# Causal mask of the wide score rows added by VectorE inside its maximum, instead of by a product on TensorE

## The chip, the cores and the metric

The kernel runs on one core of a Trainium2 chip. The metric is the device time of one execution in microseconds (us); the figure given for a kernel is the median of several executions. A profile is one further execution, recorded by the hardware profiler; its times are counted from the first instruction of the span.

## What is computed

Causal self-attention with 16 heads of 16 columns on two sequences of 512 tokens, a residual with layer norm, then a mixture of 8 experts with one shared expert, again with a residual and a layer norm. The change lies in the attention alone:

```python
qkv = jnp.einsum('bsh,oh->bso', x, Wqkv) + bqkv
...
scores = jnp.einsum('bhqd,bhkd->bhqk', q, k) * scale
causal = jnp.triu(jnp.ones((S, S), dtype=bool), k=1)
scores = jnp.where(causal, -jnp.inf, scores)
attn = jax.nn.softmax(scores, axis=-1)
out = jnp.einsum('bhqk,bhkd->bhqd', attn, v)
```

## The kernel before

Scores are computed twice. A first pass (`m_scores`) has queries on the partitions and is there only for the softmax's row maximum; it needs the causal mask, since a masked key must not win the maximum. A second pass (`st_scores`) has keys on the partitions, subtracts that maximum as two further rows of the product, goes through the exponential on ScalarE (`exps`), is masked by GpSimd (`causal`), and is multiplied with V (`pv`).

The 16 heads of each of two sequences go in groups of four, so there are 8 groups. Every engine has its own program, written out in order by hand, and engines meet at semaphores. The first pass runs three groups ahead of the second (`LAG = 3`): step s does the first pass of group s and the second pass of group s - 3.

The first pass of a group fills 11 PSUM banks, called m0 to m10 here, in the order of `m_plan`: m0 to m3 are one head each of query tile 3, whose row of keys is 512 wide; m4 to m7 are one head each of query tile 2, 384 wide; m8 and m9 are two heads each of tile 1 (256 wide); m10 is four heads of tile 0 (128 wide). Each bank is filled by TensorE with one float32r product per head, and then a bf16 product of the identity (`ident_b`) with `mask` adds -1e30 above the diagonal of the last 128 columns of each head. VectorE's `maxima` reduces the bank to one column per head of `rmax`.

There are only two such banks (`m_ps[n % 2]`): TensorE may fill bank n when VectorE has reduced bank n - 2 (`m_reduced`). VectorE takes its instructions strictly in order, and among the maxima stand other things: copies of the projections in steps 0 to 2 (`prepare`: `qk_lo`, `k_odd`, `q_op`), the low half of the transposed maxima (`max_lo`, between m2 and m3), and `normalise` (a reciprocal and a product, between m8 and m9, from step 4 on). In steps 0 to 2 TensorE does the projections' selections between the banks; in steps 3 to 7 the second pass stands between them, in the order st0, m0, m1, pv (key tiles 1, 3), max_transpose, m2, st1, pv (2), m3, m4, st2, pv (0), m5, m6, st3, m7, output transposes (none in step 3), m8, st4, m9, m10.

At the start GpSimd writes constants, among them `sel`, `mask`, `ident_b` and `v_sb`'s ones, while VectorE applies the first layer norm (L802) and ScalarE and VectorE copy the transposed weights.

Of the kernel before, what the change touches and what calls it, by code (L numbers as in the profile page):

```python
# [16 lines left out]
ALU = mybir.AluOpType  # L17
# [4 lines left out]
BF16 = mybir.dt.bfloat16  # L22
# [3 lines left out]
P = 128  # L26
NEG = -1e30
# [33 lines left out]
def build_block(nc, x, Wqkv, bqkv, Wout, bout, router_w, w_gate_up, w_down, shared_gate_up, shared_down, out):  # L61
    NB, S, D = x.shape
    H, HD = 16, 16
    NT = NB * S // P
    TB = S // P
    KC = D // P
    E, _, F2 = w_gate_up.shape
    F = F2 // 2
    FC = F // P
# [6 lines left out]
    with ctx:  # L76
        def sem(name):
            return ctx.enter_context(nc.semaphore(name))
# [5 lines left out]
        def at(name, shape, dt, offset):  # L84
            return nc.alloc_sbuf_tensor_at(name, shape, dt, offset=BASE + offset)
# [12 lines left out]
        q_op = [at(f"q_op{b}", [P, 8, S], F32R, (32 + 32 * b) * KB) for b in range(NB)]  # L98

        k_op = [[at(f"k_even{b}", [P, 8, S], F32R, (48 + 32 * b) * KB),  # L100
                 at(f"k_odd{b}", [P, 8, S], F32R, (188, 16)[b] * KB)] for b in range(NB)]
# [42 lines left out]
        def little(name, shape, dt, size):  # L144
            t = at(name, shape, dt, small[0])
            n = size
            for k in shape[1:]:
                n *= k
            small[0] += (n + 31) // 32 * 32
            return t  # L150

        ident = little("ident", [P, P], F32, 4)
        ident_b = little("ident_b", [P, P], BF16, 2)
        mask = little("mask", [P, P], BF16, 2)
        mT_hi = little("mT_hi", [16, P], F32R, 4)
        mT_lo = little("mT_lo", [16, P], F32R, 4)
        bqk = little("bqk", [P, 4], F32, 4)
# [9 lines left out]
        rmax = little("rmax", [P, 2, 16], F32, 4)  # L167
# [33 lines left out]
        m_ps = [ps[:, 4 + i, :] for i in range(2)]  # L201
# [28 lines left out]
        m_filled = sem("m_filled")  # L230
        m_reduced = sem("m_reduced")
# [103 lines left out]
        def m_plan():  # L335

            return [([0], 3), ([1], 3), ([2], 3), ([3], 3), ([0], 2), ([1], 2), ([2], 2), ([3], 2),
                    ([0, 2], 1), ([1, 3], 1), ([0, 2, 1, 3], 0)]

        def st_plan(u):  # L340

            if u < 2:
                return [(2 * u + i, 0, i, 0) for i in range(2)]
            if u < 4:
                return [(2 * (u - 2) + i, kt, i, c) for i in range(2) for kt, c in ((3, 0), (1, P))]
            return [(2 * i + k, 2, i, 256 * k) for i in range(2) for k in range(2)]

        def pt_place(j, kt):

            for u in range(5):  # L350
                for j2, kt2, i, c in st_plan(u):
                    if (j2, kt2) == (j, kt):
                        return u, 512 * i + c
# [94 lines left out]
        def _(pool):  # L448
            steps = 0

            def step(ins):
                nonlocal steps
                steps += 1
                ins.then_inc(pool_step, 1)
# [31 lines left out]
            for m, part in ((0, 0), (0, 2), (1, 1), (2, 0), (2, 1), (3, 2)):  # L486
# [2 lines left out]
                                        base=0, pattern=[[-16, 8], [-1, 16]], channel_multiplier=1))  # L489
            step(pool.affine_select(out=ident_b[:, :], in_=ident_b[:, :], compare_op=ALU.not_equal, fill=1.0,  # L490
                                    base=0, pattern=[[-1, P]], channel_multiplier=1))
            step(pool.affine_select(out=mask[:, :], in_=mask[:, :], compare_op=ALU.is_ge, fill=NEG,
                                    base=0, pattern=[[-1, P]], channel_multiplier=1))
            step(pool.affine_select(out=k_rows[:, 0:1], in_=k_rows[:, 0:1], compare_op=ALU.is_ge, fill=0.0,
                                    base=63, pattern=[[0, 1]], channel_multiplier=-1))
# [279 lines left out]
        def _(dve):  # L775
# [91 lines left out]
            def maxima(g, banks):  # L867
                for i in banks:
                    heads, qt = m_plan()[i]
                    n = M_BANKS * g + i  # L870
                    w = P * (qt + 1)
                    dve.wait_ge(m_filled, n + 1)
                    if g >= 2:
                        dve.wait_ge(mT_filled, g - 1)
                    c = 4 * MT_ORDER[heads[0]] + qt
                    dve.tensor_reduce(rmax[:, g % 2, c:c + 4 * (len(heads) - 1) + 1:4],  # L876
                                      m_ps[n % 2][:, 0:w * len(heads)].rearrange("p (h c) -> p h c", c=w),
                                      AX.X, ALU.max).then_inc(m_reduced, 1)
# [295 lines left out]
        def _(pe):  # L1174
            def mm(o, lhsT, rhs, start, stop):
                return pe.matmul(o, lhsT, rhs, start=start, stop=stop)  # L1176
# [22 lines left out]
            for w in range(3):  # L1199
                bank = enter_prep(f"W{w}")  # L1200
                for i in range(4):
                    kc, r = divmod(4 * w + i, 6)
                    last = pe.transpose(bank[:, P * i:P * i + P], wqkv_raw[:, r, kc * P:kc * P + P], ident[:, :])
                last.then_inc(prep_filled, 1)
            bank = enter_prep("WO")
            for i in range(4):
                kc, r = divmod(i, 2)
                last = pe.transpose(bank[:, P * i:P * i + P], wout_raw[:, r, kc * P:kc * P + P], ident[:, :])
            last.then_inc(prep_filled, 1)
            bank = enter_prep("RW")  # L1210
            for kc in range(KC):
                last = pe.transpose(bank[:, E * kc:E * kc + E], rw_sb[0:E, kc * P:kc * P + P], ident[0:E, 0:E])
            last = pe.transpose(bank[:, KC * E:KC * E + 4], bqk_raw[0:4, :], ident[0:4, 0:4])
# [44 lines left out]
            def prepared(name):  # L1258

                pe.wait_ge(prep_act, prep.emptied(name, "A"))  # L1260
                pe.wait_ge(prep_dve, prep.emptied(name, "D"))


            def m_scores(g, banks):

                b, gi = divmod(g, NG)
                if banks[0] == 0:
                    prepared(f"SK{b}{2 * gi + 1}")
                for i in banks:
                    heads, qt = m_plan()[i]  # L1270
                    n = M_BANKS * g + i
                    if n >= 2:
                        pe.wait_ge(m_reduced, n - 1)
                    w = P * (qt + 1)
                    for k, j in enumerate(heads):
                        pair = 2 * gi + j // 2
                        mm(m_ps[n % 2][:, w * k:w * k + w], q_op[b][:, pair, qt * P:qt * P + P],
                           k_op[b][j % 2][:, pair, 0:w], k == 0, False)
                    diagonal = m_ps[n % 2][:, 0:w * len(heads)].rearrange("p (h c) -> p h c", c=w)[:, :, w - P:w]
                    mm(diagonal, ident_b[:, :], mask[:, :].unsqueeze(1).to_broadcast([P, len(heads), P]), False, True).then_inc(m_filled, 1)  # L1280

            def max_transpose(g):
                pe.wait_ge(m_reduced, M_BANKS * (g + 1))
# [4 lines left out]
            def st_scores(g, u):  # L1288

                b, gi = divmod(g, NG)  # L1290
                n = 5 * g + u
                if u == 0:
                    pe.wait_ge(max_placed, 64 * (g + 1))
                if n == 0:
                    prepared(LAST_PREP)
                if n >= 2:
                    pe.wait_ge(exp_done, n - 1)
                opened = set()
                plan = st_plan(u)
                for k, (j, kt, i, c) in enumerate(plan):  # L1300
                    pair = 2 * gi + j // 2
                    w = S - kt * P
                    closes = all(i2 != i for _, _, i2, _ in plan[k + 1:])
                    last = mm(st_ps[n % 2][:, i, c:c + w], k_op[b][j % 2][:, pair, kt * P:kt * P + P],
                              q_op[b][:, pair, kt * P:S], i not in opened, closes)
                    opened.add(i)
                last.then_inc(st_filled, 1)
# [72 lines left out]
            for s in range(LAG, GROUPS + LAG + 1):  # L1380
# [4 lines left out]
                if on_m:  # L1385
                    m_scores(m, (0, 1))
# [170 lines left out]
```

## Time and profile before

| | |
|---|---|
| time, median of 3 runs | 303.11 us (302.74 to 303.68) |
| span of the profiled execution | 301.9 us, 4628 instructions |
| TensorE matmuls (PE) | 256.9 us busy, 85%, x1545 |
| VectorE (DVE) | 205.8 us busy, 68%, x421 |
| ScalarE (ACT) | 159.8 us busy, 53%, x236 |
| GpSimd (POOL) | 105.3 us busy, 35%, x157 |

The profiled execution has no time of its own beside the span, so 1.2 us lies between its span and the median of the runs. Shares of busy time are averages over stages with different limits. Matmuls are pipelined and their ends are modelled, so what a matmul costs is read from the distance between the starts of neighbours, and not from its duration. TensorE's matmul and weight-load rows are apart (PE and PEld).

### The profile page before, as it was taken

To read this page: it belongs to the slowest core of one execution; us is meant where nothing else is said; L and a number is where in the kernel's file an instruction comes from. 1 tells how busy PE (TensorE), PEld (TensorE's weight loads), DVE (VectorE), ACT (ScalarE), POOL (GpSimd) and SP (SyncE) were. 2 spreads that over 40 slices of the span, in tenths; PEclk is the share of its full clock that TensorE was granted. 3 is DMA by queue.
4 is the path that set the end of the run, shared out by engine and by line. 5 is a ranking of instruction groups with operands and counts; after the bars stand their busy time and mean duration, and the time that the engine had idled before them with its cause. 6 is when DMAs were issued, how large, how long until landed. Compare 5 with 4: busy or idle time off the path is not lost.

```text
span 301.9 us, 4628 instructions
## 1 busy us (share of the span) xinstructions
PE 256.9 (85%) x1545; PEld 196.1 (65%) x1545; DVE 205.8 (68%) x421; ACT 159.8 (53%) x236; POOL 105.3 (35%) x157
## 2 busy tenths in 40 slices
PE   0669899987999999998889799945879999999940
PEld 0559667654665665674678697844758888888830
DVE  2885766786666775568657828633649999999840
ACT  1313488877565565778461554461645757475400
POOL 1920000001322232335411100724626767676762
PEclk9959999999999999999799989995999999999996
DMA  7899991000744728000196300456213323232100
GB/s 244 185 83 134 134 259 44 4 3 1 257 143 167 279 48 323 3 2 0 12 350 198 115 25 2 171 108 211 103 53 92 109 70 117 66 104 70 53 25 0
DMA packets 20095, 32.97 MB, mean 109 GB/s; under 512 B 1880, under 2 KB 12904, under 8 KB 20072
## 3 DMA queue, kind: packets, MB, share of 16 engines
q1 hardware_dynamic: 17104, 27.28, 34.2%
q0 software_dynamic: 1744, 4.20, 4.5%
q10 hardware_dynamic: 1224, 1.19, 1.2%
q8 instruction: 13, 0.21, 0.3%
q14 instruction: 10, 0.08, 0.1%
HBM read 22.43 MB, written 11.02 MB: 111 GB/s over the span
## 4 chain that ended last, share of the span: by engine, by line
PE 54%; DVE 18%; POOL 9%; DMA 6%; issue 6%; ACT 5%; DVEq 0%; ACTq 0%; POOLq 0%
PE ps L1176 45%; PE ps L1318 5%; POOL rstd L473 4%; POOL xs_dram L547 2%; DVE row_sb L802 2%; DMA xs_dram<-row_sb,pos_u 2%; DVE wsl_lo L1143 2%; DMA row_sb<-L_attn_x 2%; DMA ysh_dram<-ysh_sb,pos_u 1%; DVE stats L792 1%; PE ps L1328 1%; DVE h_sb L1106 1%; PE ps L1345 1%; POOL out L565 1%; ACT pT L619 1%
## 5 line engine op out<-in xcount | busy, mean ns | idle before, releaser
L876 DVE TENSOR_REDUCE rmax<-ps 128x1 f32<-128x512 f32 (+3 forms) x88 | 54.1, 638 | 20.5 <-PE ps L1176 18.5
L519 POOL TENSOR_SCALAR_AFFINE_SELECT pT<-pT 128x512 f32<-128x512 f32 (+1 forms) x40 | 22.0, 552 | 104.5 <-ACT pT L619 104.5
L619 ACT ACTIVATE pT<-ps 128x1024 f32<-128x1024 f32 x40 | 40.7, 1026 | 26.5 <-PE ps L1176 26.5
L1143 DVE TENSOR_TENSOR wsl_lo<-wgu_sb,wsl_hi 128x1024 fp32r<-128x1024 f32 x30 | 37.9, 1270 | 2.6 <-ACT wsl_hi L742 2.6
L473 POOL TENSOR_TENSOR rstd<-var_e,mhalf 128x1 f32<-128x1 f32 (+1 forms) x21 | 26.7, 1271 | 34.6 <-DVE var_e L798 26.6
L646 ACT ACTIVATE silu_sb<-ps 128x512 f32<-128x512 f32 x23 | 13.7, 597 | 43.3 <-PE ps L1176 43.3
L1176 PE MATMUL ps<-wsl_hi,xinT_hi 128*128 128x512 f32 x60 | 28.0, 467 | 4.1 <-DVE xinT_lo L1136 3.2
L742 ACT ACTIVATE wsl_hi<-wgu_sb 128x1024 fp32r x30 | 30.3, 1065 | 1.5 <-issue 1.5
L1176 PE MATMUL ps<-wdn_sb,rhT 128*128 x120 | 28.4, 380 | 0.9 <-ACT rhT L646 0.9
L1176 PEld LDWEIGHTS ps<-wdn_sb,rhT 128*128 128x128 f32 x120 | 22.6, 189 | 4.7 <-issue 1.2
L1318 PE MATMUL ps<-pT,v_sb 128*32 128x512 f32 (+3 forms) x256 | 22.0, 441 | 2.7 <-POOL pT L519 2.3
L1176 PE MATMUL ps<-wsl_hi,xinT_lo 128*128 128x512 f32 x60 | 24.1, 402 | 0.0
L1176 PE MATMUL ps<-wsl_lo,xinT_hi 128*128 128x512 f32 x60 | 23.9, 398 | 0.0
L1176 PE MATMUL ps<-q_op,k_even 128*128 128x128 f32 (+2 forms) x64 | 22.2, 393 | 1.4 <-issue 1.1
L1176 PE MATMUL ps<-mask,ident_b 128*128 128x128 bf16 (+2 forms) x88 | 22.4, 254 | 0.0
L1176 PE MATMUL ps<-k_even,q_op 128*128 128x512 f32 (+3 forms) x64 | 20.6, 363 | 1.6 <-DVE rmax L876 1.6
L565 POOL DMA_INDIRECT out<-ysl,dest_u x15 | 17.6, 1175 | 12.2 <-POOL ysl L563 12.2
L1176 PE MATMUL ps<-k_odd,q_op 128*128 128x512 f32 (+3 forms) x64 | 19.7, 349 | 0.5 <-DVE rmax L876 0.5
L1176 PE MATMUL ps<-q_op,k_odd 128*128 128x128 f32 (+2 forms) x64 | 18.3, 331 | 0.0
L1176 PEld LDWEIGHTS ps<-k_odd,q_op 128*128 128x128 f32 x64 | 11.1, 188 | 8.7 <-DVE rmax L876 6.9
L1176 PEld LDWEIGHTS ps<-wsl_hi,xinT_hi 128*128 128x128 f32 x60 | 11.7, 195 | 7.0 <-issue 2.7
L1176 PEld LDWEIGHTS ps<-mask,ident_b 128*128 128x128 bf16 x88 | 8.4, 96 | 11.0 <-issue 6.6
(174 smaller groups left out, 610.7 us busy)
## 6 DMA issues: line engine op xcount, KB each, us to landing
wgu_sb<-L_ffn_w_gate_up SPq DMA_DIRECT2D x8, 1024.0 KB, 6.1
wdn_sb<-L_ffn_w_down SPq DMA_DIRECT2D x8, 512.0 KB, 7.7
xs_dram<-zero_sb SPq DMA_DIRECT2D x1, 3847.5 KB, 33.8
xin<-xs_dram SPq DMA_DIRECT2D x15, 256.5 KB, 2.8
ysh_dram<-zero_sb SPq DMA_DIRECT2D x1, 1920.0 KB, 38.2
ysh_in<-ysh_dram SPq DMA_DIRECT2D x15, 128.0 KB, 2.2
row_sb<-L_attn_x SPq DMA_DIRECT2D x2, 512.0 KB, 6.4
sgu_raw<-L_ffn_shared_gate_up SPq DMA_DIRECT2D x1, 1024.0 KB, 5.0
```

Of the source, the lines that this page charges most:

```text
L473: pool.tensor_tensor(rstd[:, tiles], var_e[:, tiles], mhalf[:, tiles], ALU.pow).then_inc(rstd_ready, 1)
L519: pool.affine_select(out=view, in_=view, compare_op=ALU.is_ge, fill=0.0, base=0, pattern=pattern, channel_multiplier=-1).then_inc(causal_d ...
L547: pool.indirect_dma_start(xs_dram, bass.IndirectOffsetOnAxis(pos_u[:, t:t + 1], 0), row_sb[:, t, :], None).then_inc(scattered, 16)
L565: pool.indirect_dma_start(out_rows, bass.IndirectOffsetOnAxis(dest_u[:, s:s + 1], 0), ysl[:, s % 4, :], None, bounds_check=NT * P - 1, oob ...
L619: act.activation(pT[:, u, :], st_ps[n % 2].rearrange("p i c -> p (i c)"), ACT.Exp, scale=SCALE) \
L646: return act.activation(out_ap, in_ap, func).then_inc(post_act, 1)
L742: act.activation(wsl_hi[s % 2][:, :, F * half:F * half + F], owned_half(e, half), ACT.Copy) \
L802: return dve.tensor_scalar(dst[:, t, :], src[:, t, :], mv[:, t, 0:1], rstd[:, t:t + 1], ALU.subtract, ALU.mult)
L876: dve.tensor_reduce(rmax[:, g % 2, c:c + 4 * (len(heads) - 1) + 1:4], m_ps[n % 2][:, 0:w * len(heads)].rearrange("p (h c) -> p h c", c=w), ...
L1143: dve.tensor_tensor(wsl_lo[s % 2][:, :, cols], owned_half(e, half), wsl_hi[s % 2][:, :, cols].bitcast(F32), ALU.subtract).then_inc(wsl_lo_ ...
L1176: return pe.matmul(o, lhsT, rhs, start=start, stop=stop)
L1318: last = pe.matmul(o_ps[32 * j:32 * j + 32, kt * P:S], v_sb[:, TB * b + kt, 4 * gi + j, :], pT[:, u, c:c + w], start=kt == 0, stop=kt == 2 ...
```

## The change

For query tiles 2 and 3 (`qt >= 2`, banks m0 to m7) the product with the mask is taken away: the bank is complete after its one float32r product. VectorE replaces the `tensor_reduce` of these banks by a `tensor_tensor_reduce`, which reads the bank and a mask, adds them, writes the sum back to the bank and gives the row's maximum to `rmax`. For that, `mask` grows from 128 to 512 columns: zeros, with the triangle in the last 128. Banks m8, m9 and m10 keep the product and the plain reduction.

```diff
-        mask = little("mask", [P, P], BF16, 2)
+        mask = little("mask", [P, S], BF16, 2)
...
+        def masked_by_dve(qt):
+            return qt >= 2
...
-            step(pool.affine_select(out=mask[:, :], in_=mask[:, :], compare_op=ALU.is_ge, fill=NEG,
+            step(pool.affine_select(out=mask[:, S - P:S], in_=mask[:, S - P:S], compare_op=ALU.is_ge, fill=NEG,
...
                     c = 4 * MT_ORDER[heads[0]] + qt
+                    if masked_by_dve(qt):
+                        scores = m_ps[n % 2][:, 0:w]
+                        dve.tensor_tensor_reduce(scores, scores, mask[:, S - w:S], 1.0, NEG, ALU.add, ALU.max,
+                                                 rmax[:, g % 2, c:c + 1]).then_inc(m_reduced, 1)
+                        continue
                     dve.tensor_reduce(rmax[:, g % 2, c:c + 4 * (len(heads) - 1) + 1:4],
...
-                        mm(m_ps[n % 2][:, w * k:w * k + w], q_op[b][:, pair, qt * P:qt * P + P],
-                           k_op[b][j % 2][:, pair, 0:w], k == 0, False)
+                        last = mm(m_ps[n % 2][:, w * k:w * k + w], q_op[b][:, pair, qt * P:qt * P + P],
+                                  k_op[b][j % 2][:, pair, 0:w], k == 0, masked_by_dve(qt))
+                    if masked_by_dve(qt):
+                        last.then_inc(m_filled, 1)
+                        continue
...
-                    mm(diagonal, ident_b[:, :], mask[:, :].unsqueeze(1).to_broadcast([P, len(heads), P]), False, True).then_inc(m_filled, 1)
+                    mm(diagonal, ident_b[:, :], mask[:, S - P:S].unsqueeze(1).to_broadcast([P, len(heads), P]), False, True).then_inc(m_filled, 1)
```

TensorE's program around m5 to m8 of a step in which both passes run, before (names are the moving and the stationary operand; `k_odd_61`, `k_even_60` are the first pass, `q_op_56` the second, `oT_sb` the output transposes):

```order
L1176 MATMUL ps<-k_odd_61,q_op_57 128x384 [waits m_reduced]
L1176 MATMUL ps<-mask,ident_b 128x128
L1176 MATMUL ps<-k_even_60,q_op_57 128x384 [waits m_reduced]
L1176 MATMUL ps<-mask,ident_b 128x128
L1176 MATMUL ps<-q_op_56,k_even_58 128x128 [waits exp_done]
L1176 MATMUL ps<-q_op_56,k_even_58 128x384
L1176 MATMUL ps<-q_op_56,k_odd_59 128x128
L1176 MATMUL ps<-q_op_56,k_odd_59 128x384
L1176 MATMUL ps<-k_odd_61,q_op_57 128x384 [waits m_reduced]
L1176 MATMUL ps<-mask,ident_b 128x128
L1328 MATMUL ps<-ident,oT_sb 128x128 [waits o_normed,mT_dve,oT_copied]
```

The same place after the change, where line numbers have moved by 9 to 12:

```order
L1185 MATMUL ps<-k_odd_61,q_op_57 128x384 [waits m_reduced]
L1185 MATMUL ps<-k_even_60,q_op_57 128x384 [waits m_reduced]
L1185 MATMUL ps<-q_op_56,k_even_58 128x128 [waits exp_done]
L1185 MATMUL ps<-q_op_56,k_even_58 128x384
L1185 MATMUL ps<-q_op_56,k_odd_59 128x128
L1185 MATMUL ps<-q_op_56,k_odd_59 128x384
L1185 MATMUL ps<-k_odd_61,q_op_57 128x384 [waits m_reduced]
L1340 MATMUL ps<-ident,oT_sb 128x128 [waits o_normed,mT_dve,oT_copied]
```

Three products are gone and nothing else has moved; each bank's filling still waits for the reduction two banks earlier.

VectorE's program for one group's m0 to m7 after the change (ISA is the new operation; before, each pair of its rows was one TENSOR_REDUCE):

```order
L882 ISA ps,rmax<-ps,mask 128x512 [waits mT_filled,m_filled]
L882 ISA rmax 128x1
L891 SCALAR_TENSOR_TENSOR mT_lo<-ps,mT_hi 16x128 [waits mT_act]
L882 ISA ps,rmax<-ps,mask 128x512 [waits mT_filled,m_filled]
L882 ISA rmax 128x1
L882 ISA ps,rmax<-ps,mask 128x384 [waits mT_filled,m_filled]
L882 ISA rmax 128x1
```

One call is two instructions: the addition with its running maximum, and a second one of one element per partition that gives the maximum to `rmax`. No other VectorE work changes its place.

## Rows read from the trace of the kernel before

**Rows 1.** Busy time of each engine in stretches; columns: us, busy (instructions), TensorE clock.
```profile
58.00:70.50 12.50, 10.64 (x56) 6.79 (x54) 9.80 (x17) 10.50 (x18) 0.00 (x0) 1.00 0.01 3
94.00:104.60 10.60, 10.60 (x84) 6.44 (x88) 7.35 (x15) 5.88 (x7) 2.73 (x5) 1.00 0.55 201
```

**Rows 2.** Groups by line and shape; columns: busy us, mean ns | idle before.
```profile
L876 DVE TENSOR_REDUCE rmax<-ps 128x1 f32<-128x512 f32 x32 | 21.5, 687 | 8.5 <-PE ps L1176 7.6
...
L876 DVE TENSOR_REDUCE rmax<-ps 128x1 f32<-128x384 f32 x32 | 17.0, 550 | 7.8 <-PE ps L1176 7.5
```

**Rows 3.** Timeline of TensorE at 71 us: start, us, instruction.
```profile
70.89 0.39 PE L1176 MATMUL ps<-q_op,k_odd 128*128 128x512 f32 x1
71.12 0.40 PE L1176 MATMUL ps<-k_even,q_op 128*128 128x512 f32 x1
...
71.40 0.47 PE L1176 MATMUL ps<-k_odd,q_op 128*128 128x512 f32 x1
...
71.71 0.23 PE L1176 MATMUL ps<-mask,ident_b 128*128 128x128 bf16 x1
```

**Rows 4.** Timeline of a full step, 96.9 to 107.5 us, TensorE and VectorE.
```profile
96.89 0.44 PE L1176 MATMUL ps<-k_odd,q_op 128*128 128x384 f32 x1
...
97.44 1.02 DVE L876 TENSOR_REDUCE rmax<-ps 128x1 f32<-128x384 f32 x2 [1.21 <-PE ps L1176]
...
98.78 0.48 PE L1176 MATMUL ps<-k_even,q_op 128*128 128x256 f32 x2
...
100.66 2.69 DVE L876 TENSOR_REDUCE rmax<-ps 128x2 f32<-128x512 f32 x4
...
101.99 0.51 PE L1176 MATMUL ps<-k_odd,q_op 128*128 128x512 f32 x1
...
107.52 0.44 PE L1176 MATMUL ps<-k_odd,q_op 128*128 128x384 f32 x1
```

**Rows 5.** Timeline of step 3, 72 to 77.7 us, TensorE and VectorE.
```profile
72.37 0.50 PE L1176 MATMUL ps<-k_even,q_op 128*128 128x512 f32 x1 [0.32 <-DVE rmax L876]
...
76.60 1.02 DVE L876 TENSOR_REDUCE rmax<-ps 128x1 f32<-128x384 f32 x2 [1.64 <-PE ps L1176]
...
77.67 0.50 PE L1176 MATMUL ps<-k_even,q_op 128*128 128x256 f32 x2
```

**Rows 6.** Timeline of steps 0 to 2, 44 to 63.5 us, TensorE and VectorE.
```profile
44.38 0.51 PE L1176 MATMUL ps<-k_even,q_op 128*128 128x256 f32 x2 [0.50 <-DVE rmax L876]
...
55.35 0.45 PE L1176 MATMUL ps<-k_odd,q_op 128*128 128x384 f32 x1 [0.50 <-DVE rmax L876]
...
62.67 0.68 DVE L876 TENSOR_REDUCE rmax<-ps 128x1 f32<-128x512 f32 x1
...
63.41 0.44 PE L1176 MATMUL ps<-k_even,q_op 128*128 128x384 f32 x1 [0.64 <-DVE rmax L876]
```

**Rows 7.** Groups by line and shape: other VectorE operations.
```profile
L1106 DVE TENSOR_TENSOR h_sb<-ps,silu_sb 128x512 f32<-128x512 f32 x15 | 10.3, 684 | 2.4 <-PE ps L1176 2.3
...
L856 DVE TENSOR_SCALAR k_odd<-ps,k_rows,k_ones 128x512 fp32r<-128x512 f32 x4 | 3.2, 802 | 0.8 <-ACT k_even L580 0.8
...
L1124 DVE TENSOR_SCALAR var_e<-mv 128x1 f32<-128x1 f32 x15 | 2.3, 154 | 0.5
...
L892 DVE RECIPROCAL orec<-ps 128x16 f32<-128x16 f32 x8 | 2.0, 252 | 2.0 <-PE ps L1328 2.0
```

**Rows 8.** Timeline of the start, GpSimd and VectorE.
```profile
10.52 0.19 POOL L479 MEMSET mask<- 128x128 bf16 x1
...
10.85 1.79 POOL L482 MEMSET v_sb<- 128x2048 f32 x1
...
6.98 0.38 DVE L795 BATCH_NORM_AGGREGATE mv<-stats 128x2 f32<-128x6 f32 x4
...
8.74 4.05 DVE L802 TENSOR_SCALAR row_sb<-row_sb,mv,rstd 128x256 f32<-128x256 f32 x1 [1.17 <-POOL rstd L473]
...
20.70 1.38 DVE L802 TENSOR_SCALAR row_sb<-row_sb,mv,rstd 128x256 f32<-128x256 f32 x4 [1.15 <-POOL rstd L473]
```

## Prediction

> **What bounds the kernel now.** I read the busy time in stretches first, since the page's shares mix stages. In a step in which both passes run, TensorE is busy for all 10.60 us and VectorE for 7.35 [rows 1]; the granted clock there is 1.00, so it is at its upper level, 2.4 GHz. TensorE thus sets such a step, and each instruction taken from it is worth something unless a wait takes its place. The step-2 stretch just before is another picture: TensorE 10.64 of 12.50 us, VectorE 9.80, ScalarE 10.50; there none is full, and they wait for one another. Second I read the timeline, for what TensorE waits for at each bank of the first pass. With two banks, VectorE's delay from a filled bank to its release is never far: at 63.41 TensorE begins m4 of group 2 directly behind the reduction that starts at 62.67 and takes 0.68 (0.06 from its end to the product), after 0.64 of idle time; at 44.38 and 55.35 it also starts behind a reduction [rows 6]. So the change trades the resource that is full for one that is not full but stands in a loop with it.
>
> **What a mask product costs TensorE.** The ends of matmuls are modelled, so I take starts. A 512-wide product follows another after 71.12 - 70.89 = 0.23 us. From one such product over a mask to the next is 71.40 - 71.12 = 0.28, and the product behind a mask takes 71.71 - 71.40 = 0.31 instead of 0.23 [rows 3]. The mask costs 0.05 + 0.08 = 0.13 us. Eight a group are 1.04, all 64 are 8.3 us.
>
> **What the new operation costs VectorE.** No row shows it. Its first instruction has one PSUM and one SBUF operand at 512 columns, as the product at L1106, 684 ns; the reduction that it replaces takes 687 [rows 2, 7]. I take no difference; the upper end is L856's 802, so 0.115 more. The second gives one value a partition. Four small aggregations back to back take 0.38, 0.095 each [rows 8]; a lone one-column operation takes 154 ns, the dearest small one 252 [rows 7]. The read can begin only when the maximum is complete, so I take a value nearer to the lone row: 0.14. Call what one masked reduction adds, both to the release of its bank and to the start of the next VectorE instruction, d. Forecast d = 0.14, bounds 0 (an operation of 687 with a hidden read; an instruction more cannot be cheaper than none) and 0.115 + 0.25 = 0.365.
>
> The Trainium skill (VectorE: DVE Perf Modes, Two Vector instructions with no wait between them, and The DRAIN you can't avoid) says that an operation which writes out its accumulator is two instructions, and that the next one waits until the pipe is empty, so that fusing brings nothing and the count of operations is to be kept small. Two reductions of 384 in a row take 1.02 [rows 4], less than twice the 0.55 of one [rows 2], so the trace does not show every row waiting for the end of the one before. What full waiting would cost is the second rival below.
>
> **A full step, replayed with d.** Two pieces behave differently.
>
> From m5 to m8 (96.89 to 98.78, 1.89 us): m5's reduction starts at 97.44, 0.55 behind the product [rows 4]. Without the mask I put it at 0.47, since the mask's slot and part of its delay go. Two reductions in a row then end at 0.47 + 1.02 + 2d = 1.49 + 2d, and m8, which needs m6's release, can start 0.06 later: 1.55 + 2d. TensorE alone would reach m8 at 1.89 - 3 x 0.13 = 1.50. So VectorE's loop ends last for any d above zero, and this piece changes by -0.34 + 2d: -0.06 at 0.14.
>
> From m8 to the next m5 (98.78 to 107.52, 8.74 us): m8, m9 and m10 are as before. m1 of the next group starts at 101.99, behind the second of the four reductions that begin at 100.66 (m10's) [rows 4], so m0's mask in front of it filled a wait and saves nothing. Masks of m1, m2, m3 and m4 count in full: -0.52. VectorE has the room: 7.35 + 8 x 0.14 = 8.5 of about 10.0 us. TensorE's next wait is for ScalarE's and GpSimd's share of the second pass (pv of key tile 0), which moves with st1, itself earlier by two or three masks; I see no new wait there.
>
> Steps 4 to 7 have the first piece, and the four passages between steps 3 and 7 the second: 4 x (-0.34 + 2d) - 2.08.
>
> **Step 3** has no output transposes between m7 and m8, and m8 (77.67) already follows m6's reduction (76.60 + 1.02) by 0.05 [rows 5]: its piece of 1.62 from m5 becomes 1.55 + 2d, so -0.07 + 2d. At its start m2 (72.37) waits for m0's reduction: two masks less, one dearer reduction: -0.26 + d. Together -0.33 + 3d.
>
> **Groups 0 to 2** hold 24 masks, 3.1 us at most. Most of them stand in front of the waits for a reduction at 44.38, 55.35 and 63.41 [rows 6] and only lengthen those. I count seven that come through: m0 to m4 of group 1, which stand before the projection products that the wait at 55.35 hangs on, m7 of group 1 and m1 of group 2: -0.91. On the same chain lie five reductions that get dearer: m6 of group 0 (to 44.38), m5 of group 1 (to 55.35), m1, m2 and m3 of group 2: + 5d. The ends are -3.1 and, at d = 0.365, +0.9.
>
> **The start.** VectorE's first norm instruction takes 4.05 us at 8.74, where four of them later take 1.38. It ends at 12.79, just behind GpSimd's run of fills, whose last ends at 10.85 + 1.79 = 12.64 [rows 8]: the fills hold VectorE up. The mask's fill grows by 384 columns at (1.79 - 0.19) / 1920 = 0.83 ns: +0.32. VectorE is on the chain of waits from there to the first projections, so I count all of it: +0.33 with rounding. If VectorE slips in earlier it is 0.
>
> **Sum.** 0.33 - 0.91 - 0.33 - 2.08 - 1.36 + (5 + 3 + 8)d = -4.35 + 16d. At d = 0.14 that is -2.1: a span of 299.8 from 301.9, and 301.0 us from the median of 303.11, if the 1.2 us around the span stays. Each 0.1 us of d is worth 1.6 us; the gain is gone at d = 0.27. A difference under 0.3%, 0.9 us, can't be told from none: faster needs d under 0.22, slower d over 0.33. Nothing later absorbs it: what follows the attention waits for its own predecessors, not for a clock time.
>
> **Rivals.**
> - TensorE alone counts: VectorE's delays hide behind the second pass, all 64 masks come through, less the start: 303.1 - 8.3 + 0.3 = 295.1. For it: TensorE is at 10.60 of 10.60. Against it: starts directly behind a reduction at 63.41 and 77.67 [rows 5, 6]. Chance 0.09, with all that falls below 299.6.
> - The read is fully exposed: it takes the lone 154 ns and neither it nor its successor overlaps (that overlap being 2 x 0.55 - 1.02 = 0.08 now) [rows 2, 4]. d = 0.23, sum -0.7: 302.4, no change that can be told. Chance 0.20, for d from 0.22 to 0.33.
> - Slower: the new operation is dear, 0.115 + 0.25 = 0.365 a time. Then the loop from m5 over VectorE to m8 is 1.55 + 0.73 = 2.28 instead of 1.89 in every step, and five dear reductions delay groups 0 to 2 by more than the masks give: -4.35 + 5.8 = +1.5, 304.6. It decides from d = 0.27 on. Chance 0.17.
> - The forecast, d between 0.05 and 0.22, 299.6 to 302.2: chance 0.54.
>
> So faster 0.63, same 0.20, slower 0.17. Range 298.8 (d = 0) to 304.2 (d = 0.34), which leaves out about 0.08 below and 0.10 above; the likeliest case's own range is 299.6 to 302.2.
>
> **What would show it.** Two new VectorE rows per masked bank, together 0.83 us at 512 columns, the sum of the pair 0.14 over 687. Steps of 10.05 us between m5 and m5 instead of 10.63, with TensorE idle before m7 or m8 behind the new operation. The first norm instruction ending 0.3 later. TensorE's first m2 of step 3, at 72.37 before, within half a microsecond of that (0.33 - 0.91 + 5d - 0.26 + d = 0.0), so that the gain comes after it, step by step. The prediction is wrong if the pair takes less than 0.75 or more than 0.95 us, or if steps shorten by a full 1.04 in spite of it (then the loop through the two banks was not what ends last), or if step 3 begins more than a microsecond earlier or later (then the waits of groups 0 to 2 were read wrongly).

## The result, and the profile after

The changed kernel takes 299.79 us (median of 4 runs, 298.63 to 300.98) against 303.39 us (302.74 to 304.25) for the kernel before: a ratio of 0.9879, 95% interval 0.9845 to 0.9914, so 1.2% faster. The profiled execution has a span of 298.1 us, and 299.91 us as its time. In a second comparison (last experiment but one) the ratio was 0.9913 (0.9877 to 0.9949). The change of 3.6 us was forecast at 2.1; 299.79 us lies inside the range of 298.8 to 304.2, and just inside the likeliest case's own 299.6 to 302.2. Single runs more than 1.5% above the fastest of their kernel count as slow and are left out of the ratios: of all runs told here that is five of ten with the fused operation beside the mask product (the other five have a median of 303.09 us) and one of sixteen of the kernel before in the last comparison.

Busy time in the two stretches of [rows 1], changed kernel (columns as there):

```profile
58.00:70.50 12.50, 9.92 (x44) 6.36 (x42) 10.22 (x25) 9.80 (x16) 0.00 (x0) 1.00 0.01 2
94.00:104.60 10.60, 10.57 (x77) 6.44 (x74) 7.81 (x22) 6.24 (x8) 2.79 (x6) 1.00 0.58 201
```

TensorE is still full in a step in which both passes run, with fewer products, and VectorE is 0.46 us busier in the same stretch, which is now half a microsecond longer than a step; eight times 0.14 would have been 1.1 us. The granted clock is 1.00 in both, as before.

The new operation in the groups by line and shape, beside a reduction that stayed (columns: busy us, mean ns, idle before):

```profile
L882 DVE CUSTOM_DVE_ANT_0 ps<-ps,mask 128x512 f32<-128x512 f32 x32 | 21.9, 702 | 6.2 <-PE ps L1185 6.0
L882 DVE CUSTOM_DVE_ANT_0 ps<-ps,mask 128x384 f32<-128x384 f32 x32 | 17.8, 577 | 5.0 <-PE ps L1185 4.9
L885 DVE TENSOR_REDUCE rmax<-ps 128x2 f32<-128x512 f32 x16 | 11.0, 690 | 1.9 <-PE ps L1185 1.3
L882 DVE DVE_READ_ACCUMULATOR2_ANT rmax<- 128x1 f32 x64 | 9.0, 140 | 0.0
```

The first instruction takes 15 ns (512 wide) and 27 ns (384) more than the reduction of [rows 2]; the read of the maximum takes 140 ns and never has idle time ahead of it. What the pair costs must be read from a timeline. This is a full step of the changed kernel, TensorE and VectorE, as in [rows 4]; PEld is the weight load that leads a product:

```profile
94.25 0.44 PE L1185 MATMUL ps<-k_odd,q_op 128*128 128x384 f32 x1
94.73 0.57 DVE L882 CUSTOM_DVE_ANT_0 ps<-ps,mask 128x384 f32<-128x384 f32 x1 [0.86 <-PE ps L1185]
95.21 0.14 DVE L882 DVE_READ_ACCUMULATOR2_ANT rmax<- 128x1 f32 x1
95.21 0.60 DVE L882 CUSTOM_DVE_ANT_0 ps<-ps,mask 128x384 f32<-128x384 f32 x1
95.41 0.19 PEld L1185 LDWEIGHTS ps<-k_odd,q_op 128*128 128x128 f32 x1 [0.23 <-DVE rmax L882]
95.73 0.14 DVE L882 DVE_READ_ACCUMULATOR2_ANT rmax<- 128x1 f32 x1
96.04 0.48 PE L1185 MATMUL ps<-k_even,q_op 128*128 128x256 f32 x2
...
97.92 1.28 DVE L885 TENSOR_REDUCE rmax<-ps 128x2 f32<-128x512 f32 x2
99.25 0.49 PE L1185 MATMUL ps<-k_odd,q_op 128*128 128x512 f32 x1
...
104.35 0.44 PE L1185 MATMUL ps<-k_odd,q_op 128*128 128x384 f32 x1
```

From m5 (94.25) to m5 (104.35) the step is 10.10 us, against 10.63 in [rows 4]. The read starts at 95.21, before the 0.57 us row of its own operation has ended (95.30), and the next fused operation starts with it. So the bank is released 0.48 + 0.14 = 0.62 us after the start, where the plain reduction took 0.55: 0.07 more. The next VectorE instruction starts after 0.48 us, where plain reductions follow at 1.02 - 0.55 = 0.47 [rows 2, 4]: 0.01 more. The name d of the prediction thus stands for two numbers, 0.07 and about 0.01, and neither is 0.14.

The waits of groups 0 to 2 and of step 3, TensorE in the timeline of the changed kernel, which answer to [rows 5, 6], with m6 of group 0 ahead of them:

```profile
41.37 0.33 PE L1185 MATMUL ps<-k_even,q_op 128*128 128x384 f32 x1
...
43.63 0.51 PE L1185 MATMUL ps<-k_even,q_op 128*128 128x256 f32 x2 [0.66 <-DVE rmax L882]
...
54.08 0.44 PE L1185 MATMUL ps<-k_odd,q_op 128*128 128x384 f32 x1 [0.46 <-DVE rmax L882]
...
62.01 0.44 PE L1185 MATMUL ps<-k_even,q_op 128*128 128x384 f32 x1 [0.67 <-DVE rmax L882]
...
70.72 0.50 PE L1185 MATMUL ps<-k_even,q_op 128*128 128x512 f32 x1 [0.52 <-DVE rmax L882]
```

The waits that were to swallow the masks hardly grew: 0.50 to 0.66, 0.50 to 0.46, 0.64 to 0.67. m2 of step 3 starts at 70.72 instead of 72.37, when the prediction had set "within half a microsecond".

The start, VectorE and GpSimd, as in [rows 8]:

```profile
8.83 5.54 DVE L806 TENSOR_SCALAR row_sb<-row_sb,mv,rstd 128x256 f32<-128x256 f32 x4 [1.17 <-POOL rstd L477]
...
10.61 0.52 POOL L483 MEMSET mask<- 128x512 bf16 x1
```

The mask's fill takes 0.52 us instead of 0.19. The four norm instructions together take 5.54 us, and took 5.22 before: +0.32, as costed.

Stage by stage, by the starts of TensorE's products. The marks are m0 of group 0, the first st0, m5 of step 4, m5 and m8 of step 7: 35.47, 70.58, 86.28, 118.13 and 120.02 us before, 35.06, 68.95, 84.15, 114.46 and 116.26 after. The last column is the kernel with the mask left out of the maximum altogether, told below.

| stage | predicted, d = 0.14 | before | after | change | mask left out |
|---|---|---|---|---|---|
| start, first norm | +0.33 | 5.22 | 5.54 | +0.32 | +0.32 |
| groups 0 to 2 | -0.21 | 35.11 | 33.89 | -1.22 | -1.52 |
| step 3, to m5 of step 4 | -0.43 | 15.70 | 15.20 | -0.50 | -0.69 |
| three full steps | -1.74 | 31.85 | 30.31 | -1.54 | -1.74 |
| m5 to m8 of step 7 | -0.06 | 1.89 | 1.80 | -0.09 | -0.16 |
| sum | -2.11 | | | -3.03 | -3.79 |

The rest of the 3.8 us between the spans lies mostly at the first projections, and no run ties it to the change. Eleven of their products follow one another at 0.43 us before, seven after, and the later ones at 0.23: 4 x 0.20 = 0.8 us. In a second profile of the changed kernel there are five, with the late fill alone ten. Before, the granted clock reads 0.50 there up to 23 us, the lower level of 1.2 GHz; after, it reads 1.00 while seven products still come at 0.43, so that the record does not settle what slows them. Behind the attention it is plainer. Windows of 2 us of the changed kernel:

```profile
138.00:140.00 2.00, 0.96 (x8) 0.58 (x4) 1.90 (x10) 2.00 (x3) 0.73 (x2) 1.00 0.00 0
140.00:142.00 2.00, 0.89 (x8) 0.17 (x8) 1.50 (x4) 0.29 (x1) 1.70 (x3) 0.80 0.00 0
142.00:144.00 2.00, 2.00 (x12) 1.07 (x5) 1.69 (x4) 0.00 (x0) 0.00 (x0) 0.50 0.00 0
...
152.00:154.00 2.00, 2.00 (x9) 1.81 (x8) 0.90 (x2) 1.42 (x3) 0.00 (x0) 0.50 1.10 350
```

TensorE was busy for 0.96 and 0.89 of 2 us, the clock fell, and the next full window ran at 0.50; it rose, fell again between 150 and 152 (0.86 on average) and was at 0.50 behind it. The kernel with the late fill (below), which comes to the transposes of 149.08 us 0.09 us later, falls at the first place too (0.51 from 142 to 144) but keeps its clock at the second, although TensorE had been busy there for 0.84 of the 2 us from 148 to 150, against 0.92:

```profile
152.00:154.00 2.00, 2.00 (x13) 1.70 (x12) 1.29 (x2) 1.92 (x3) 0.00 (x0) 1.00 1.11 352
```

From the output transposes of step 8 to the end the profiles of the changed kernel and of that one take 173.65 and 170.49 us with the same program there; how much of that is clock was not taken apart. So single times say little about a microsecond, and the stages above are the sharper measure: they repeat within 0.03 us in the two profiles of the changed kernel.

### The profile page after: what moved, and what is told of

Read it like the earlier page. It is cut to its first block, busy times and chain, and to the rows that moved or that the text cites. A ratio compares the mean times of both kernels' runs of the same rounds, so it can differ in the third digit from the quotient of the medians.

```text
span 298.1 us, 4564 instructions
## 1 busy us (share of the span) xinstructions
PE 254.6 (85%) x1481; PEld 196.2 (66%) x1481; DVE 209.4 (70%) x485; ACT 159.5 (53%) x236; POOL 105.6 (35%) x157
## 4 chain that ended last, share of the span: by engine, by line
PE 48%; DVE 22%; POOL 11%; issue 7%; ACT 5%; DMA 4%; DVEq 0%; ACTq 0%; POOLq 0%
PE ps L1185 39%; POOL rstd L477 6%; PE ps L1330 6%; DVE wsl_lo L1152 3%; POOL xs_dram L551 2%; DVE row_sb L806 2%; DVE h_sb L1115 2%; DMA xs_dram<-row_sb,pos_u 2%; DMA row_sb<-L_attn_x 2%; PE ps L1357 1%; DVE stats L1129 1%; DVE stats L796 1%; DVE ysl L1127 1%; DVE ps L882 1%; PE ps L1340 1%
## 5 line engine op out<-in xcount | busy, mean ns | idle before, releaser
L882 DVE CUSTOM_DVE_ANT_0 ps<-ps,mask 128x512 f32<-128x512 f32 (+1 forms) x64 | 39.3, 639 | 11.2 <-PE ps L1185 10.9
L1330 PE MATMUL ps<-pT,v_sb 128*32 128x512 f32 (+3 forms) x256 | 23.0, 455 | 2.7 <-POOL pT L523 2.3
L1185 PE MATMUL ps<-k_even,q_op 128*128 128x512 f32 (+3 forms) x64 | 20.0, 353 | 2.6 <-DVE rmax L882 2.1
L1185 PE MATMUL ps<-q_op,k_even 128*128 128x128 f32 (+2 forms) x64 | 20.6, 369 | 1.4 <-issue 1.1
L1185 PE MATMUL ps<-k_odd,q_op 128*128 128x512 f32 (+3 forms) x64 | 20.4, 359 | 0.9 <-DVE rmax L882 0.5
L885 DVE TENSOR_REDUCE rmax<-ps 128x2 f32<-128x512 f32 (+1 forms) x24 | 16.2, 689 | 3.7 <-PE ps L1185 3.0
L1185 PEld LDWEIGHTS ps<-k_even,q_op 128*128 128x128 f32 x64 | 11.2, 189 | 8.4 <-DVE rmax L882 5.8
L1185 PEld LDWEIGHTS ps<-q_op,k_even 128*128 128x128 f32 x64 | 11.8, 194 | 6.6 <-issue 5.2
```

What stands on the lines that cost most here:

```text
L882: dve.tensor_tensor_reduce(scores, scores, mask[:, S - w:S], 1.0, NEG, ALU.add, ALU.max, rmax[:, g % 2, c:c + 1]).then_inc(m_reduced, 1)
L1330: last = pe.matmul(o_ps[32 * j:32 * j + 32, kt * P:S], v_sb[:, TB * b + kt, 4 * gi + j, :], pT[:, u, c:c + w], start=kt == 0, stop=kt == 2 ...
```

## The experiments

**The longer fill alone.** The mask has 512 columns, but the products and reductions are those of before. Edit against the kernel before:

```diff
-        mask = little("mask", [P, P], BF16, 2)
+        mask = little("mask", [P, S], BF16, 2)
...
-            step(pool.affine_select(out=mask[:, :], in_=mask[:, :], compare_op=ALU.is_ge, fill=NEG,
+            step(pool.affine_select(out=mask[:, S - P:S], in_=mask[:, S - P:S], compare_op=ALU.is_ge, fill=NEG,
...
-                    mm(diagonal, ident_b[:, :], mask[:, :].unsqueeze(1).to_broadcast([P, len(heads), P]), False, True).then_inc(m_filled, 1)
+                    mm(diagonal, ident_b[:, :], mask[:, S - P:S].unsqueeze(1).to_broadcast([P, len(heads), P]), False, True).then_inc(m_filled, 1)
```

> The kernel before with nothing changed but the mask's fill on GpSimd: 512 columns instead of 128 (the products on TensorE use the last 128). Theory of the start: VectorE's first norm instruction is held until GpSimd's run of fills ends, so it ends 0.33 us later (13.1 instead of 12.8 us), the first projection starts 0.33 us later (18.0 instead of 17.7), full steps stay at 10.63 us, and the time goes up by 0.3 us. Rival: the fill is hidden, the norm instruction ends at 12.8 as before and the time stays.

One run, 303.63 us, span 301.9; the kernel before on the same chip had 302.46 (301.77 to 304.19), so the time of one run says nothing about 0.3 us, and the rows decide. The norm takes 5.54 us, the steps 10.61 to 10.62, groups 0 to 2 take 35.09. The fill alone lengthens the norm by 0.32 us, and the first projection starts at 17.98 instead of 17.67.

**The mask left out.** Banks m0 to m7 get no mask product and keep the plain reduction, so the maximum also sees keys behind the diagonal: this kernel leaves out the masking of these maxima. Edit against the changed kernel:

```diff
-                    if masked_by_dve(qt):
-                        scores = m_ps[n % 2][:, 0:w]
-                        dve.tensor_tensor_reduce(scores, scores, mask[:, S - w:S], 1.0, NEG, ALU.add, ALU.max,
-                                                 rmax[:, g % 2, c:c + 1]).then_inc(m_reduced, 1)
-                        continue
```

> The changed kernel with the plain reduction of before in m0 to m7: no mask product and no masked addition there, so that the maximum of these rows is taken over masked keys too (that part of the computation is left out). It shows what TensorE's saving is worth when VectorE gets no dearer. Theory of the loop: m7 still waits for m5's reduction, only 0.07 us earlier, so a full step is 10.03 us (10.10 with the new operation, 10.63 before) and the time 0.3 to 0.7 us under the changed kernel's: 299.1 to 299.5. Rival, TensorE alone: it was the dearer VectorE operation that ate the rest, a full step falls by all eight masks to 9.6 us, and the time to about 295.4.

297.16 us (296.26 to 298.74, 4 runs), ratio 0.9831 (0.9778 to 0.9883). Its full step on TensorE, m5, m7, m8, m1 and m5:

```profile
93.81 0.44 PE L1180 MATMUL ps<-k_odd,q_op 128*128 128x384 f32 x1
...
94.91 0.45 PE L1180 MATMUL ps<-k_odd,q_op 128*128 128x384 f32 x1
...
95.55 0.48 PE L1180 MATMUL ps<-k_even,q_op 128*128 128x256 f32 x2
...
98.76 0.49 PE L1180 MATMUL ps<-k_odd,q_op 128*128 128x512 f32 x1
...
103.85 0.44 PE L1180 MATMUL ps<-k_odd,q_op 128*128 128x384 f32 x1
```

The step is 10.04 us, not 9.6: even with no VectorE cost at all only 0.59 of the 1.04 us come through, and TensorE alone doesn't count. Over all stages it is 4.11 us of 8.3, and the fused operation costs the difference between the last two columns of the table, 0.76 us, just more than the 0.3 to 0.7 that was expected. The time came some 2 us below what was expected from 299.79. The kernel before, too, had 0.9 us less in this comparison (302.46 against 303.39), and the rest is no more than two times of one kernel differ by.

**The fused operation beside the mask product.** Both add the mask, so TensorE has all its products.

```diff
                         last = mm(m_ps[n % 2][:, w * k:w * k + w], q_op[b][:, pair, qt * P:qt * P + P],
-                                  k_op[b][j % 2][:, pair, 0:w], k == 0, masked_by_dve(qt))
-                    if masked_by_dve(qt):
-                        last.then_inc(m_filled, 1)
-                        continue
+                                  k_op[b][j % 2][:, pair, 0:w], k == 0, False)
```

> The changed kernel with the eight mask products back on TensorE beside the new VectorE operation (the mask is added twice). It shows what the new operation costs by itself. Theory of the loop: its 0.07 us at the release hides behind the mask products in full steps (m6's release comes 1.63 us after m5 starts, TensorE reaches m8 after 1.89), so these stay at 10.63 us; groups 0 to 2 and step 3 lose 0.1 to 0.5 us at their waits, the longer fill 0.33: 303.8 to 304.2. Rival, the operation is paid each time: 64 x 0.07 = 4.5 us more, 308.

303.68 us (299.39 to 306.51, 10 runs), ratio 0.9979 (0.9932 to 1.0025): no difference that can be told, and not the 308 of the rival. Two m5 of its timeline stand 10.68 us apart:

```profile
97.77 0.45 PE L1185 MATMUL ps<-k_odd,q_op 128*128 128x384 f32 x1
...
108.45 0.44 PE L1185 MATMUL ps<-k_odd,q_op 128*128 128x384 f32 x1
```

That is 0.05 over the step of before, which was expected to stay. The expectation had looked at m6 and m8 alone; m7 waits for m5, and its weight load starts 1.23 us behind m5 (99.00), 0.05 behind the end of the read of m5's maximum (98.81 + 0.14), where it was 1.16 before (98.05 - 96.89). Groups 0 to 2 take 35.40, 0.29 longer. A dear operation (0.365 a time) is out by its rows, 0.76 us for the pair at 512 columns.

**The late fill.** The changed kernel, but the three blocks of zeros are filled after the norm, where GpSimd has time.

```diff
-            step(pool.memset(mask[:, :], 0.0))
+            step(pool.memset(mask[:, S - P:S], 0.0))
...
+            step(pool.memset(mask[:, 0:S - P], 0.0))
```

> The changed kernel with the mask's 384 columns of zeros filled after the selections, so that the run of fills in front of the first norm is as long as before. Theory of the start: the norm instruction ends 0.33 us earlier and the time falls by 0.3 us, to 299.5, with full steps of 10.10. Rival: GpSimd's later work is then what VectorE waits for, and nothing is gained.

298.10 us (296.88 to 301.33, 4 runs), ratio 0.9880 (0.9806 to 0.9953). The norm is back at 5.22, the fill of the rest runs at 15.38:

```profile
8.67 5.22 DVE L807 TENSOR_SCALAR row_sb<-row_sb,mv,rstd 128x256 f32<-128x256 f32 x4 [1.17 <-POOL rstd L477]
...
15.38 0.43 POOL L503 MEMSET mask<- 128x384 bf16 x1
```

So the 0.32 us is the fill's, and can be had back. In the time it can't be told apart from the changed kernel's.

**The fused operation for m0 alone, for m2 alone, and for m5 to m7 alone.** In each, the other banks have product and reduction as before.

```diff
-        def masked_by_dve(qt):
-            return qt >= 2
+        def masked_by_dve(i):
+            return i == 0
```

and `i == 2`, `i in (5, 6, 7)` in the others.

> The changed kernel with the fused operation for bank m0 of each group alone; m1 to m7 have their mask product and plain reduction again, as before. Loop theory: m0's mask stood ahead of the wait of m1 for the second-last reduction of the group before and only filled it, so a full step stays at 10.62 us as before (up to 10.64), and the span is that of the kernel before plus the longer mask fill, some 302. Rival, each of the eight masks brings the same share of the 0.52 us by which the changed kernel's steps are shorter: 10.55.

> The changed kernel with the fused operation for bank m2 of each group alone; the other banks have their mask product and plain reduction again. Loop theory: m2's mask lies behind the wait of m1 and ahead of no wait for VectorE, so its whole product comes through, less a little for the dearer operation: a full step of 10.50 us (10.49 to 10.53). Rival, each of the eight masks brings the same share of 0.52: 10.55. If VectorE's extra time counted in full wherever the operation stands: 10.57 or more.

> The changed kernel with the fused operation for banks m5, m6 and m7 of each group alone; m0 to m4 have their mask product and plain reduction again. Loop theory: from m5 to m8 two maxima on VectorE end last, so of three masks only 0.10 us comes through (1.79 instead of 1.89), and a full step is 10.52 (10.50 to 10.54). Rival, each mask brings the same share of the 0.52 of a step: 10.42. TensorE alone: 10.23.

302.14, 299.43 and 300.86 us, one run each (301.99 before beside the first two, 302.29 beside the third). TensorE in the first, m8, the following m1 and m5:

```profile
98.39 0.48 PE L1185 MATMUL ps<-k_even,q_op 128*128 128x256 f32 x2
...
101.60 0.50 PE L1185 MATMUL ps<-k_odd,q_op 128*128 128x512 f32 x1
...
107.12 0.44 PE L1185 MATMUL ps<-k_odd,q_op 128*128 128x384 f32 x1
```

From m8 to m1 are 3.21 us, to the hundredth what they are before (101.99 - 98.78), in the changed kernel (99.25 - 96.04) and with no mask at all (98.76 - 95.55): m0's mask fills a wait and brings nothing. The steps of this kernel are 10.61 to 10.63. With m2 alone they are 10.49 to 10.51, 0.12 shorter, nearly the whole price. With m5 to m7 alone they are 10.53 to 10.54, so three masks bring 0.08. An equal share for each mask (10.55, 10.55, 10.42) misses the first two by 0.04 to 0.08 in opposite directions and the third by 0.12. In groups 0 to 2 the three kernels save 0.07, 0.27 and 0.32 us.

**Normalising after m10.** With the late fill, VectorE's reciprocal and product of the group before go behind the maxima of m9 and m10, which is what m1 waits for in every step.

```diff
-                if 0 <= s - LAG - 1 < GROUPS:
-                    normalise(s - LAG - 1)
...
+                if 0 <= s - LAG - 1 < GROUPS:
+                    normalise(s - LAG - 1)
```

> The changed kernel with the late fill of the mask's first three blocks, and with the instructions that normalise the output of the group before moved behind the maxima of m9 and m10 in VectorE's program. Loop theory: m1 of the next group waits for VectorE to come past this work to m10's maximum (0.35 us of wait in the changed kernel), so a full step gets shorter by about 0.25, from 10.10 to 9.85, and the time by 0.8 to 1.0 against the kernel with the late fill alone: some 297.2 us. Rival, the order of VectorE there is hidden behind the second pass or is lost where the normalised output comes later to the output transposes: 10.10, or longer where m7's neighbours then wait.

298.01 us (296.97 to 298.31, 6 runs), ratio 0.9871 (0.9840 to 0.9902). The step is 9.96 to 9.98, half of the shortening expected:

```profile
96.14 2.37 DVE L886 TENSOR_REDUCE rmax<-ps 128x2 f32<-128x512 f32 x3 [0.17 <-PE ps L1186]
...
97.39 0.39 PE L1186 MATMUL ps<-mask,ident_b 128*128 128x512 bf16 x1
...
98.56 0.19 PEld L1186 LDWEIGHTS ps<-k_odd,q_op 128*128 128x128 f32 x1 [0.53 <-DVE rmax L886]
```

Three reductions that together take 2.0 us when they follow directly (four take 2.69 [rows 4]) now span 2.37. The last can't start before m10 is filled, whose mask product is at 97.39. The wait of m1 is now for filling and reducing m10 itself, and no order on VectorE shortens that.

**The output transposes ahead of m7.** As the last one, and in TensorE's program the transposes stand ahead of m7.

```diff
-                if on_m:
-                    m_scores(m, (7,))
...
+                if on_m:
+                    m_scores(m, (7,))
```

> As the kernel with the normalising instructions behind the maxima of m10, and with the output transposes of a step ahead of m7 in TensorE's program instead of behind it. Loop theory: m7's wait for the release of m5 is filled by the transposes, so from m5 to m8 takes 1.68 us instead of 1.79 and a full step is another 0.1 shorter, 9.75; time about 0.4 less. Rival, from m5 to m8 is set by the two maxima on VectorE alone: 1.79 and the step as without this edit; or the transposes wait for the normalised output, which now comes later, and the step is longer.

297.53 us (296.88 to 298.64, 6 runs), ratio 0.9864 (0.9831 to 0.9897). Steps 9.86 to 9.87: another 0.10, as expected. The times of this kernel and the last overlap.

**Both again on one chip.** The changed kernel and the last one, unaltered.

> The changed kernel once more, unaltered, as the standard for the next kernel on the same chip. Loop theory: steps of 10.10 us as before, whatever the time is; time 298 to 300.5, the scatter coming from the stretches at half clock outside the attention steps. Rival, the gain of the first comparison was partly luck of those stretches: a time within 1.5 us of the kernel before.

> The kernel with the late fill, the normalising instructions behind the maxima and the transposes ahead of m7, once more on the same chip as the changed kernel. By steps: 4 x 0.23 us less in the attention and 0.33 less at the start, so 1.2 us less than the changed kernel. Rival: the runs of both scatter by as much, and the difference of the medians is below 0.5 us or of the other sign.

298.84 us (297.16 to 301.46, 11 runs) for the changed kernel, 297.09 us (296.04 to 298.66, 6 runs) for the other, 302.29 before; ratios 0.9913 (0.9877 to 0.9949) and 0.9848 (0.9807 to 0.9889). The difference of the medians is 1.75 us, on the side that was expected (1.2), and against the intervals, which still overlap, it is likely but not certain. The steps repeat: 10.10 and 9.86. The second kernel from m5 over the transposes and m7 to m8:

```profile
94.58 0.44 PE L1186 MATMUL ps<-k_odd,q_op 128*128 128x384 f32 x1
...
95.61 0.60 PE L1341 MATMUL ps<-ident,oT_sb 128*128 128x128 f32 x4
...
95.94 0.19 PEld L1186 LDWEIGHTS ps<-k_odd,q_op 128*128 128x128 f32 x1
...
96.25 0.50 PE L1186 MATMUL ps<-k_even,q_op 128*128 128x256 f32 x2
```

The weight load ahead of m7 has no wait any more (0.23 us in the changed kernel), and from m5 to m8 are 1.67 us instead of 1.79. Now it is m8 that starts behind a reduction, 0.05 us behind the end of the read of m6's maximum (96.06 + 0.14): the path that the prediction had taken for this piece ends last only here. This is the best version seen: about 1.5% under the kernel before.

## Why the prediction came out as it did

**The sign and the mechanism held.** Steps of 10.10 us were forecast at 10.05; VectorE's delay stands in a loop with TensorE over two banks, so that neither the full 1.04 us a step (TensorE alone) nor a loss came out. m0's mask brings nothing, m2's nearly all, as replayed. The term of the start (+0.33) was +0.32, and the late fill shows its cause. From m8 of step 7 to the end are 181.88 us before and 181.84 after, so nothing shows that the time behind the attention absorbed any of it, though two kernels with the same program there differ by 3 us (173.65 and 170.49).

**The step that failed is the count in groups 0 to 2**: "Most of them stand in front of the waits for a reduction at 44.38, 55.35 and 63.41 [rows 6] and only lengthen those. I count seven that come through." With the masks left out, 1.52 us come through in these groups, not 0.91. The prediction had named this test itself: m2 of step 3 more than a microsecond earlier means that these waits were read wrongly. It came 1.65 us earlier, and 1.24 if one counts from m0 of group 0, so that the start has no part in it. By pieces between the products that wait:

| piece of groups 0 to 2 | predicted, masks alone | predicted, d = 0.14 | mask left out | changed kernel |
|---|---|---|---|---|
| m0 to m8 of group 0 | 0 | +0.14 | -0.47 | -0.34 |
| to m7 of group 1 | -0.65 | -0.51 | -0.60 | -0.52 |
| to m4 of group 2 | -0.26 | +0.16 | -0.21 | -0.13 |
| to the first st0 | 0 | 0 | -0.24 | -0.23 |

The seven masks that were counted came through nearly as counted. The fault is in the two pieces that were put at nothing, the first and the last. In group 0 m8, at 44.38, waits for the reduction of m6, and that had to wait for neither m6's filling nor m6's mask. On VectorE it follows directly on the copy `qk_lo`, which waits for ScalarE's `qk_hi`, and that for the last of TensorE's projection products ahead of m6. Before, then after:

```profile
41.96 0.40 PE L1176 MATMUL ps<-tT_hi,wT_lo 128*128 128x512 f32 x1
42.39 0.69 ACT L580 ACTIVATE qk_hi<-ps,bqk 128x512 fp32r<-128x512 f32 x1 [0.99 <-PE ps L1176]
43.12 0.75 DVE L840 SCALAR_TENSOR_TENSOR qk_lo<-ps,bqk,qk_hi 128x512 fp32r<-128x512 f32 x1 [0.47 <-ACT qk_hi L580]
43.78 1.01 DVE L876 TENSOR_REDUCE rmax<-ps 128x1 f32<-128x384 f32 x2
...
41.14 0.39 PE L1185 MATMUL ps<-tT_hi,wT_lo 128*128 128x512 f32 x1
41.57 0.69 ACT L584 ACTIVATE qk_hi<-ps,bqk 128x512 fp32r<-128x512 f32 x1 [0.88 <-PE ps L1185]
42.29 0.75 DVE L844 SCALAR_TENSOR_TENSOR qk_lo<-ps,bqk,qk_hi 128x512 fp32r<-128x512 f32 x1 [0.28 <-ACT qk_hi L584]
42.96 0.56 DVE L882 CUSTOM_DVE_ANT_0 ps<-ps,mask 128x384 f32<-128x384 f32 x1
```

From m0 that product starts after 6.49 us before (41.96 - 35.47) and 6.08 after (41.14 - 35.06), since the masks of m0 to m5 stand ahead of it. The reduction of m6 moves with it, by 0.41 as well, and m8 by 0.34, which is 0.41 less the 0.07 that the operation adds to a release. The wait grew by 0.16 only. It is the chain that the prediction had followed in group 1 ("m0 to m4 of group 1, which stand before the projection products that the wait at 55.35 hangs on") and had not looked for in group 0. In group 2 the masks of m4 to m7 stand behind the last of the three waits, and no reason was given to leave them out. m4's and m5's do fall into a further wait, m6's at 65.38 (0.16 us of idle time before, 0.28 after), but from m6 to the first st0 takes 4.95 us instead of 5.20 (68.95 - 64.00, 70.58 - 65.38). A wait for VectorE swallows what TensorE saves between the product that released the chain and the waiting product, and nothing that lies ahead of that or behind the wait. Step 3 shows the other side: there m2 waits for m0's reduction, so m1's mask only lengthens its wait (0.32 to 0.52), and from the first st0 to m2 takes 1.77 us instead of 1.79, where two masks less one dearer reduction, -0.12, were forecast.

**d was mis-sized.** 0.14 was taken, between 0 and 0.365; the rows show 0.07 to a release and 0.01 to the next start. The sum's 16 x 0.14 = 2.24 us for the dearer operation became 0.76. The bounds held it; the value was wrong because the read was put behind the main operation, when it starts 0.08 to 0.09 us ahead of that row's end. The pair takes 0.62 + 0.14 = 0.76 us at 512 columns, and 0.83 was forecast. The Trainium skill (VectorE: DVE Perf Modes, Two Vector instructions with no wait between them) says that an operation which writes out its accumulator is two instructions, and that each is held until the earlier ones have finished where its operands begin in other quadrants of partitions than those before. All begin at partition 0 here, and the trace agrees: two instructions, and no idle time ahead of 64 reads. The same page's The DRAIN you can't avoid says that the next operation doesn't start until the pipe is empty, but also that one which is not held starts earlier. The prediction took up the first half alone; the trace agrees with the second, since the read starts 0.09 us before its operation's row ends and the next fused operation starts with the read, at 95.21.

**In the loop two errors cancelled.** From step 3 on the masks were to bring 3.77 us and brought 2.59, and the operation was to take back 1.54 and took 0.46 (by the table, with the mask left out and changed). So the forecast of these stages, -2.23, lies 0.1 us from the measured -2.13 by luck. From m5 to m8 the masks were to bring 0.34 and the operation to take back 2 x 0.14: -0.06. With the mask left out it is -0.15 to -0.16, and changed it is -0.09 to -0.10. The prediction had m8 wait for m6. In fact m7 waits for m5 (the 0.23 us above), and behind it m7's products, the transposes and m8 come in order, 0.63 us from 95.41 to 96.04 (0.64 with no mask). The kernel with the transposes ahead of m7 shows that this order was the cause. From m8 to the next m5 it was -0.43 instead of -0.52, and -0.44 with the mask left out: a mask is worth 0.11 us there, where 0.13 was taken from one place at 512 columns.

**The size.** The stages sum to -3.0 us, forecast -2.1: -1.0 of the difference is from groups 0 to 2, and +0.1 from step 3 and the loop. The measured -3.6 us (interval -4.7 to -2.6 from the ratio) has room for -3.0, and so has the second comparison, whose 0.9913 gives -2.6 (-3.7 to -1.5). Whether the true gain is nearer to either can't be settled from so few runs.

## What to carry to other kernels

Where an engine waits for another, ask which earlier instruction released the one it waits for, and follow that through every engine (here VectorE, ScalarE, TensorE): time saved ahead of that release moves the wait instead of filling it, and only what is saved between it and the wait is lost. In a loop over two buffers count a mask product (or any small piece) by its place, since in this step the same 0.13 us product was worth 0, 0.03 or 0.12. And where executions of one program differ by microseconds, compare lengths of stages from start to start within it, not spans.

## What the runs showed of the hardware

A fused addition and maximum over 128x512 in PSUM takes 702 ns, 15 more than the plain maximum, though it also writes the sum back and reads a second operand; its read of 140 ns overlaps the operations on both sides, and the pair adds 0.07 us to a release and 0.01 to the start of the next operation. GpSimd's fills hold VectorE's norm at the start: a fill longer by 0.33 us lengthens it by 0.32, and a fill moved behind it gives that back. The Trainium skill (SBUF — State Buffer, Who interferes with whom) says that a VectorE instruction in a two-port mode and a GpSimd instruction exclude each other for the whole instruction; the trace agrees that VectorE stands still, but for a row of five fills, and not for one; in which mode its instruction ran no run shows. TensorE's clock falls to 1.2 GHz at places that differ between executions of kernels with the same program there, and the times of one kernel spread by some 4 us (297.16 to 301.46), while two profiled executions of it that lie 1.2 us apart (299.91 and 298.72) have attention steps that agree to 0.01.
